# Attention scores in PSUM: head pairs of 1024 columns for the exponentials, two banks instead of three for the maxima

## The diff under test

The exponentials get four banks, two pairs of two: the two heads of a pair lie in neighbouring banks and are read by one activation of 1024 columns. The bank comes from the ring for the maxima, which has two banks now. The semaphores count pairs, and TensorE waits before a pair, not before each head. The Q projection has one more wait, on an eviction of V that lies three blocks back.

```diff
-    RING = 3
+    RING = 2
...
             def exps(b, u):
                 pairs = NP * b + u
                 if pairs >= 4:
                     act.wait_ge(S["o_ps"], pairs // 2 * 2 - 2)
-                for e in (1, 0):
-                    n = 2 * pairs + 1 - e
-                    act.wait_ge(S["t_ps"], n + 1)
-                    act.activation(prob[:, u % 4, 2 * F * e:2 * F * (e + 1)], PS[:, RING + n % RING, :],
-                                   ACT.Exp, scale=SCALE0).then_inc(S["prob_ready"], 1)
+                act.wait_ge(S["t_ps"], pairs + 1)
+                first = RING + 2 * (pairs % 2)
+                act.activation(prob[:, u % 4, :], PS[:, first:first + 2, :].rearrange("p a f -> p (a f)"),
+                               ACT.Exp, scale=SCALE0).then_inc(S["prob_ready"], 1)
...
+                if b >= 4:
+                    pe.wait_ge(S["v_evac"], b - 3)
...
             def wait_less_max(b, u, second):
-                n = 2 * (NP * b + u) + second
-                if u == 0 and not second:
+                if second:
+                    return
+                if u == 0:
                     pe.wait_ge(S["m_stacked"], 32 * (b + 1))
-                if n >= RING:
-                    pe.wait_ge(S["prob_ready"], n - RING + 1)
+                if NP * b + u >= 2:
+                    pe.wait_ge(S["prob_ready"], NP * b + u - 1)
 
             def score_less_max(b, u, second, st):
 
-                n, e = 2 * (NP * b + u) + second, 1 - second
+                e = 1 - second
                 z, pr, head = b % NSTACK, pair(u), slice(64 * e, 64 * e + 64)
-                mm = pe.matmul(PS[:, RING + n % RING, st * F:(st + 1) * F],
+                mm = pe.matmul(PS[:, RING + 2 * ((NP * b + u) % 2) + e, st * F:(st + 1) * F],
                                kst[head, z, pr, st * P:(st + 1) * P], qst[head, z, pr, :],
                                start=True, stop=True)
-                if st:
+                if second and st:
                     mm.then_inc(S["t_ps"], 1)
...
-                pe.wait_ge(S["prob_ready"], 2 * (NP * b + 2 * r + 2))
+                pe.wait_ge(S["prob_ready"], NP * b + 2 * r + 2)
```

More of the change, by code:

```diff
@@ L319, in load_stacks @@
                 if b >= NSTACK:
-                    sp.wait_ge(S["t_ps"], 2 * NP * (b - NSTACK + 1))
+                    sp.wait_ge(S["t_ps"], NP * (b - NSTACK + 1))
                 z = b % NSTACK
@@ L479, in spread_k_g @@
                 if b == 1:
-                    pool.wait_ge(S["t_ps"], 2 * NP * NB)
+                    pool.wait_ge(S["t_ps"], NP * NB)
                 if b >= 2:
@@ L646, in spread_k_a @@
                 if b == 0:
-                    act.wait_ge(S["t_ps"], 2 * NP * NB)
+                    act.wait_ge(S["t_ps"], NP * NB)
                 for v in range(KA):
@@ L926, in spread_k @@
                 if b == 0:
-                    dve.wait_ge(S["t_ps"], 2 * NP * NB)
+                    dve.wait_ge(S["t_ps"], NP * NB)
                 if b >= 2:
@@ L1243, in up @@
                 if b == 1:
-                    pe.wait_ge(S["prob_ready"], 2 * NP * NB)
+                    pe.wait_ge(S["prob_ready"], NP * NB)
                 if b >= 2:
```

## The program it belongs to

```python
q = einsum('oc,bct->bot', Wq, layernorm(x)) + bq      # 8 blocks b, 128 channels, 256 positions
k = einsum('oc,bcs->bos', Wk, ctx) + bk
v = einsum('oc,bcs->bos', Wv, ctx) + bv
q, k, v = (a.reshape(b, 16, 8, 256) for a in (q, k, v))
dot = einsum('bhdt,bhds->bhts', q, k) / sqrt(8)
mask = target_mask[:, :, :, None] * source_mask[:, :, None, :]
dot = mask * dot - (1.0 - mask) * 1e6
amap = softmax(dot, axis=-1) * mask
out = einsum('bhts,bhds->bhdt', amap, v)
```

## Where the time went without the edit

| what | value |
|---|---|
| median of 3 runs | 362.07 us (359.86 to 365.61) |
| profiled execution, its own time | 358.89 us |
| its span | 357.1 us |
| VectorE busy | 290.3 us (81%) |
| TensorE busy | 282.1 us (79%) |
| ScalarE busy | 189.2 us (53%) |
| GpSimd busy | 120.6 us (34%) |
| row maxima (L761), first and last start | 22.0 and 138.3 us |
| exponentials (L548), first and last start | 43.2 and 155.2 us |
| ScalarE's eviction of 1024 columns of PSUM (L674, in a later stage), mean | 1026 ns |
| VectorE busy, 60 to 80, 100 to 120, 120 to 140 us | 17.44, 17.07, 19.69 of 20 us |

### Profiler output for the unedited kernel

The page is one execution under the profiler, slowest core; times in us unless marked ns, Lnnn a source line. Parts: engine busy times, 40 slices in busy tenths (PEclk is TensorE's granted clock), DMA queues, the critical chain, the costliest instruction groups (busy, mean ns, idle before and its releaser), DMA issues.

```text
span 357.1 us, 6095 instructions
## 1 busy us (share of the span) xinstructions
PE 282.1 (79%) x2072; PEld 140.4 (39%) x2082; DVE 290.3 (81%) x598; ACT 189.2 (53%) x331; POOL 120.6 (34%) x184
## 2 busy tenths in 40 slices
PE   2459687886787799884776678888898889999994
PEld 1212342333233333331455344455556534444441
DVE  2489778886879999998999597888886497888885
ACT  3401377866878769763454346667666153333332
POOL 2580413357273556655279631223211000000000
PEclk9999999899999999998899889999999999999998
DMA  5697683746755000700000300000000000000000
GB/s 151 192 311 228 171 261 100 237 140 196 235 169 141 5 4 6 237 0 0 3 0 3 117 1 0 2 3 0 2 0 2 2 1 1 15 15 25 22 15 29
DMA packets 34950, 27.14 MB, mean 76 GB/s; under 512 B 3000, under 2 KB 34248, under 8 KB 34664
## 3 DMA queue, kind: packets, MB, share of 16 engines
q1 hardware_dynamic: 34920, 26.75, 24.7%
HBM read 19.27 MB, written 8.20 MB: 77 GB/s over the span
## 4 chain that ended last, share of the span: by engine, by line
PE 36%; DVE 35%; issue 10%; DMA 7%; ACT 5%; SPq 4%; POOL 2%; ACTq 0%; DVEq 0%; POOLq 0%
PE PS L1386 13%; DVE m L761 6%; DMA maxima<-mrows 4%; DVE m L940 3%; PE PS L1121 3%; DVE qst L941 3%; PE PS L1153 3%; PE PS L1304 3%; DVE recip_z L777 2%; PE PS L1182 2%; PE PS L1333 2%; PE PS L1429 2%; DVE amax L898 2%; DVE wide L892 2%; SPq L268 2%
## 5 line engine op out<-in xcount | busy, mean ns | idle before, releaser
L761 DVE TENSOR_REDUCE m<-PS 128x2 f32<-128x512 f32 x128 | 79.9, 680 | 15.5 <-PE PS L1121 15.1
L548 ACT ACTIVATE wide<-PS 128x512 f32<-128x512 f32 x128 | 68.6, 594 | 27.4 <-PE PS L1153 27.1
L1121 PE MATMUL PS<-kst,qst 64*128 64x256 bf16 x256 | 48.8, 311 | 7.0 <-DMA kst<-qk_rows 4.8
L1153 PE MATMUL PS<-qst,kst 64*128 64x256 bf16 x256 | 41.6, 281 | 13.4 <-DVE m L761 6.5
L1182 PE MATMUL PS<-wide,vz 128*32 128x256 f32 x512 | 41.7, 398 | 1.9 <-ACT ozs L570 1.6
L713 ACT ACTIVATE hr<-hr 128x512 f32<-128x512 f32 x32 | 20.2, 630 | 40.1 <-DVE hr L1006 40.1
L1386 PE MATMUL PS<-w1f,xt 128*128 128x512 f32 x64 | 32.8, 594 | 0.0
L1386 PE MATMUL PS<-w2f,xt 128*128 128x512 f32 x64 | 32.7, 592 | 0.0
L1153 PEld LDWEIGHTS PS<-qst,kst 64*128 64x128 bf16 x256 | 16.4, 96 | 40.4 <-ACT wide L548 19.5
L1006 DVE TENSOR_TENSOR hr<-PS,wide 128x512 f32<-128x512 f32 x32 | 22.0, 689 | 9.2 <-PE PS L1386 8.3
L1050 DVE SCALAR_TENSOR_TENSOR acc<-hr,gates,acc 128x256 f32<-128x256 f32 x56 | 26.9, 481 | 1.2
(11 more groups left out here) (142 smaller groups left out, 524.1 us busy)
## 6 DMA issues: line engine op xcount, KB each, us to landing
qst<-qk_rows SPq DMA_DIRECT2D x7, 512.0 KB, 4.1
kst<-qk_rows SPq DMA_DIRECT2D x7, 512.0 KB, 5.5
qk_rows<-parts SPq DMA_DIRECT2D x8, 384.0 KB, 2.9
qk_rows<-parts SPq DMA_DIRECT2D x8, 256.0 KB, 3.1
qk_rows<-parts SPq DMA_DIRECT2D x8, 128.0 KB, 3.8
gate_mask<-in_mask_rows SPq DMA_DIRECT2D x1, 1024.0 KB, 7.2
w1f<-in_w_t SPq DMA_DIRECT2D x1, 1024.0 KB, 8.0
w2f<-in_w_t SPq DMA_DIRECT2D x1, 1024.0 KB, 8.5
```

The lines of the kernel that those rows point to most:

```text
L548: act.activation(prob[:, u % 4, 2 * F * e:2 * F * (e + 1)], PS[:, RING + n % RING, :], ACT.Exp, scale=SCALE0).then_inc(S["prob_ready"], 1)
L761: dve.tensor_reduce(m32[:, :, e, pr], PS[:, n % RING, :].rearrange("p (w s) -> p w s", w=2), AX.X, ALU.max, negate=True).then_inc(S["s_max ...
L1121: mm = pe.matmul(PS[:, n % RING, tt * F:(tt + 1) * F], qst[head, z, pr, tt * P:(tt + 1) * P], kst[head, z, pr, :], start=True, stop=True)
L1153: mm = pe.matmul(PS[:, RING + n % RING, st * F:(st + 1) * F], kst[head, z, pr, st * P:(st + 1) * P], qst[head, z, pr, :], start=True, stop ...
```

## Measured

The edit cost 4.7% of the run time.

The changed kernel takes 377.01 us (median of 4 runs, 375.04 to 379.01), the one before 360.97 us in the same comparison. The ratio is 1.047, with a 95% interval of 1.037 to 1.057: slower by about 16 us, and above the range of the prediction.

A forecast was written before the change was run, and what follows sets the result against it. VectorE was taken to set the pace from about 43 to 157 us. 362 us plus 3 (refill cadence) plus 4.5 (holds) minus 1.5 (exponentials) minus about 1 (hidden by the DRAM wait) gave 367, 8 in 10 between 359 and 375.

The forecast's parts named there:

- the sum: Whole kernel: 362 + 3 + 4.5 - 1.5 - about 1 = 367 us.
- What bounds the stage: From about 43 to 157 us VectorE sets the pace; its 84 row maxima are 52.7 us of work from 57 to 141.
- The gain: Exponentials: 0.05 us saved per pair, about 3 us of ScalarE; with the fourth bank, 1 to 2 us at the end.
- One reduction, 0.62 us, is lost at about one such hold in each of seven blocks or a little more: Row maxima on VectorE: whenever TensorE is held up, one finished bank less is in stock, costing 4 to 5 us.
- the holds of the kernel before: TensorE held up 1.43 us before the K projection, and by the wait for stacked maxima, VectorE idling 1.17 and 1.60 us.
- The cadence term: Two-bank refills with the weighing between: 1.35 us per pair against 1.30 for reductions alone, some 3 us over 56 pairs.
- The part hidden behind the maxima from DRAM: About 1 us of the loss disappears behind the wait for maxima from DRAM.
- The strongest way to the other side: TensorE's 16.4 us of waits for exponentials starve VectorE; four banks remove them, the DRAM wait hides the shallower ring: near 357 us.

## Review

### Why the prediction was wrong

The main cause of the measured outcome is the third PSUM bank that the row maxima lost. With the maxima's ring cut from three banks to two and everything else left as it was, the kernel took 380.4 us, where the kernel before took 359.5 in the same comparison, and the whole change 377.0. A block, below, is one of the 8 sequences, with 16 row maxima; its maxima end with their turn, a transposition on TensorE.

- **The forecast was 367 us, 8 times in 10 between 359 and 375; 377.0 was measured.** The direction and the place were right: a loss on VectorE's path through the shallower ring, with little gained by the exponentials. The size was off: the sum had 5 us of loss and 16 came.
- **What bounds the stage: right.** VectorE sets the pace, and its idle time between the first exponential and the last row maximum went from 13.7 to 24.7 us. That is 11.0 of the 12.3 us by which this stretch grew.
- **The gain: right in kind.** The prediction allowed 0.05 us for each of 64 pairs and 1 to 2 us at the end, the fourth bank included. ScalarE's exponentials went from 68.6 to 65.0 us of busy time, 0.056 us per pair. The fourth bank brought 2.9 us by itself (380.4 to 377.5 us). With it in place, one instruction for two heads brought nothing that can be measured (377.5 to 377.0 us). Making the exponentials wait for both heads, with three banks on either side, cost nothing (359.5 us, ratio 1.0025). The Trainium skill, "Perfetto Trace Analysis", section "Optimizing Scalar/DVE Operations", says that grouping into larger operations can improve throughput if the engine is saturated. The trace agrees: ScalarE wasn't, it idled 27.4 us before exponentials in the kernel before.
- **The step that failed: "One reduction, 0.62 us, is lost at about one such hold in each of seven blocks or a little more".** That was the prediction's price for a finished bank less in stock when TensorE is held up. It took the holds of the kernel before as given. In fact the shallower ring makes new holds. Before, VectorE idled at 19 row maxima, 15.1 us in all; after, at 31, 26.0 us. The mean gap is hardly longer (0.79 and 0.84 us), but there are many more. When VectorE is at a long instruction (a reciprocal of 1.75 us, a weight pass of 1.2 to 1.3), TensorE fills two banks and stands in the middle of a step. With it stand the scores for the exponentials, also where their own banks are free: row maxima ended 15.3 us of TensorE's waits before those scores, for 6.5 before. TensorE's extra work comes later by that wait, when VectorE has too little stock.
- **Where the new idle time lies.** Most of it is behind the projections of Q and K, in five blocks: there VectorE idled 3.5 us before and 10.5 after, 7.0 of the 10.9 us added. Behind the projection of V it went from 2.8 to 4.6 us. Behind the swap of the sums it rose only from 5.7 to 6.8 us: with two banks it was 1.18 to 1.24 us in four blocks and 2.05 in the last; with three it was 0.23 us and nothing in the last two, but 3.04 us in an earlier one, in which TensorE waited 2.17 us for the maxima from DRAM. Not every gap has a long instruction of VectorE before it: one of 2.40 us, behind a K projection, came in a block without a reciprocal, at the lower clock (the projection took 1.19 us and not 0.67).
- **The end of the last block of maxima was not in the sum either.** From the last row maximum to the turn of the maxima it took 1.5 us before and 6.1 after. TensorE had stood 2.31 us while VectorE was at a reciprocal of 1.75 us and a weight pass of 1.16, and had its remaining steps to do at a granted clock of 0.53. From the turn before to this one it took 12.9 us before and 19.4 after, and these 4.6 us are most of the difference. The prediction read its holds from another block, from 93 to 108 us, and never priced VectorE's own long instructions.
- **A term that was missing: the clock.** From the first exponential to the last row maximum TensorE's granted clock was 0.98 before and 0.90 after, and from there to the last exponential 1.00 and 0.84. The mean lies between the engine's two levels, 2.4 and 1.2 GHz. Where the lower level was granted (0.50 in the changed kernel from 84 to 88 us), eight matmuls of the weighing took 1.08 us and not 0.64. With two unused matmuls put in front of the second half of each step, where TensorE mostly waits, the kernel with the shallow ring had 0.98 again in the first stretch, and took 375.6 us and not 380.4. The intervals of the two ratios overlap at their ends, but the stretch with the added matmuls is 4.4 us shorter in the trace, and the one behind it, without them, no shorter. So 4 to 5 us of the loss is probably the clock's; that the added matmuls helped by shifting the steps isn't excluded. The Trainium skill, "TensorE: Matmul & The Clock Gate", section "A second HAM failure mode: psum-queue depth-cycling", describes a kernel in which TensorE cycles through PSUM banks, idles briefly between groups of matmuls and moves back and forth between the two levels. The trace agrees: from 76 to 96 us the granted clock of the changed kernel went from 1.00 over 0.80 to 0.50 and back over 0.85 to 1.00, in stretches of 4 us.
- **The cadence term, 3 us for 1.35 us against 1.30 a pair: about right in size, its mechanism open.** VectorE's time on row maxima rose from 79.9 to 82.3 us, and to 83.2 with the bank taken away alone. But it shows before any weighing stands between the maxima: in the first block a maximum in an unbroken row took 0.60 us with three banks, 1.21 a pair and not 1.30, and 0.68 with two. The run that was to test the weighing's part, with the weighing moved between the two halves of a step, took 393.9 us. TensorE then waited for the exponentials in front of the weighing (16.9 us of its weight loads' time, for 3.5), which brought a larger cost of its own.
- **The part hidden behind the maxima from DRAM, about 1 us: right in kind.** In the changed kernel TensorE hardly waited for them any more before the scores for the exponentials, 0.4 us for 13.3 (weight loads and matmuls together).
- **The strongest way to the other side did not come about.** It said that TensorE's waits for exponentials, 16.4 us, starve VectorE, and that a fourth bank would bring the time near 357 us. The fourth bank was worth 2.9 us.

That the lost bank is the cause is shown by the run that changed nothing else. What stays open is how the part outside the clock divides between VectorE's long instructions and TensorE's own work. The timeline shows both, and no run took one away alone.

### What to carry to other kernels

Before a buffer moves from one ring to another, ask which of the two consumers sets the pace, and leave the depth with that one. A ring between two busy engines should cover the longest other instruction on either side: count the long instructions in both programs, and ask at each which work of the other engine it pushes back. In TensorE's program the wait on a full ring also stops everything behind it, other consumers' work too, and here the granted clock fell as well, from 0.98 to 0.90.

### What the runs showed of the hardware

- One instruction reads 1024 columns across two PSUM banks in 1025 ns, hardly less than two of 512 columns in a row (1.08 us). For 2048 columns four narrow ones in a row took 2.01 to 2.20 us and two wide ones 1.94 us.
- A kernel with about a hundred added matmuls, whose output is not used, took 375.6 us and the one without them 380.4. The granted clock went from 0.91 to 0.98 in the stretch in which they stood in TensorE's waits.
- Row maxima of 512 columns follow each other more slowly when PSUM has only two banks for them: 0.68 us each in an unbroken row, for 0.60 with three.
